# One-hot products on TensorE in place of a store and a gather for the last three tiles of a top-1 expert layer

## The edit

In the second FFN the rows of expert tiles 20, 21 and 22 are no longer stored and gathered. For the six pairs of one of these tiles and a token tile that can have tokens in it (13, 14, 15), VectorE scales a one-hot of the slot's lane by the router weight (`weights_by_token`), TensorE transposes it inside the loop, ScalarE copies it out of PSUM (`by_lane`), and behind the loop TensorE multiplies it by `ys` (`near_rows`). VectorE adds the three sums to `X` (`add_near`). The gathers of token tiles 12 to 15 wait for stores up to expert tile 19 only; slots beyond it are clamped to the last stored row, and their weight is zero (`far_w`). The adds of token tiles 0 to 9 are put inside the loop, up to two per expert tile. Two semaphores of the start are merged into one.

```diff
@@ -24,6 +24,12 @@
 NJ = NT + E - 1
 
 READY = [t + E for t in range(NT)]
+
+
+DIRECT = 3
+NEAR = NJ - DIRECT
+PAIRS = [(j, t) for j in range(NEAR, NJ) for t in range(j - E + 1, NT)]
+T_DIRECT = NT - DIRECT
 RING = 6
 HRING = 4
 W1C = F + FC
@@ -136,6 +142,11 @@
         ys = sb("ys", [P, NJ, H])
         yg = sb("yg", [P, NT, H])
 
+        in_tile = sb("in_tile", [P, len(PAIRS)])
+        by_token = sb("by_token", [P, len(PAIRS), P])
+        by_lane = sb("by_lane", [P, len(PAIRS), P])
+        far_w = sb("far_w", [P, DIRECT])
+
         decay_t = sb("decay_t", [P, 1])
         decay = sb("decay", [P, 1])
         decay_row = sb("decay_row", [P, SEQ])
@@ -181,17 +192,19 @@
 
         psRank, psRow = psV, psG
 
+        near_bank = [psD, psQ, psG]
+
         x_in, xt_in = sems("x_in", 3), sem("xt_in")
         w1_in, b2_in = sem("w1_in"), sem("b2_in")
         w2_in, aw_in, cst_in, half_in = sem("w2_in"), sem("aw_in"), sem("cst_in"), sem("half_in")
         order = sem("order")
-        iota_sb, nh_set, idle_sb = sem("iota_sb"), sem("nh_set"), sem("idle_sb")
+        pool_set, idle_sb = sem("pool_set"), sem("idle_sb")
 
         var_sb, rstd_sb = sems("var_sb", 3), sems("rstd_sb", 3)
         sum_sb = sem("sum_sb")
         xn_sb = sems("xn_sb", 2)
         xn1_sb = sem("xn1_sb")
-        xt_ps, xt_sb = sems("xt_ps", 3), sems("xt_sb", 3)
+        xt_ps, xt_sb = sems("xt_ps", 2), sems("xt_sb", 2)
         pow_sb, rw_ps, rw_sb = sem("pow_sb"), sem("rw_ps"), sem("rw_sb")
 
         logit_ps = sem("logit_ps")
@@ -206,6 +219,9 @@
         y_out = sems("y_out", NJ)
         yg_in = sems("yg_in", NT)
         add_sb, out_st = sem("add_sb"), sem("out_st")
+        by_token_sb, by_lane_sb = sem("by_token_sb"), sem("by_lane_sb")
+
+        direct_ps = sem("direct_ps")
 
         dt_sb, wo_sb, wr_ps = sem("dt_sb"), sem("wo_sb"), sem("wr_ps")
         v_ps, q_ps, g_ps, scan_sb, yq_sb = sem("v_ps"), sem("q_ps"), sem("g_ps"), sem("scan_sb"), sem("yq_sb")
@@ -253,7 +269,7 @@
             for g in range(NG):
                 store_xn(g)
 
-            for j in range(NJ):
+            for j in range(NEAR):
                 store_y(1, j)
             store_out(8, 12)
             store_out(12, 14)
@@ -293,16 +309,17 @@
 
             def gather_back(k, t0, t1):
                 for t in range(t0, t1):
-                    for j in range(READY[t - 1] if t else 0, READY[t]):
+                    ready = min(READY[t], NEAR) if k else READY[t]
+                    for j in range(READY[t - 1] if t else 0, ready):
                         pool.wait_ge(y_out[j], 16 * (k + 1))
-                    pool.indirect_dma_start(out=yg[:, t, :], out_offset=None, in_=y_dram[k][0:READY[t] * P, :],
+                    pool.indirect_dma_start(out=yg[:, t, :], out_offset=None, in_=y_dram[k][0:ready * P, :],
                                             in_offset=bass.IndirectOffsetOnAxis(ap=slot_row[:, t:t + 1], axis=0)
                                             ).then_inc(yg_in[t], 16)
 
-            nc.gpsimd.memset(neg_half[:, :], -0.5).then_inc(nh_set, 1)
+            nc.gpsimd.memset(neg_half[:, :], -0.5).then_inc(pool_set, 1)
             nc.gpsimd.iota(iota_tile[:, :, :], [[1, NJ], [0, NT]], channel_multiplier=0)
-            nc.gpsimd.iota(iota_lane[:, :, :], [[1, P], [0, TG]], channel_multiplier=0).then_inc(iota_sb, 1)
-            pool.wait_ge(nh_set, 1)
+            nc.gpsimd.iota(iota_lane[:, :, :], [[1, P], [0, TG]], channel_multiplier=0).then_inc(pool_set, 1)
+            pool.wait_ge(pool_set, 1)
             for g in range(NG):
                 rsqrt_x(0, g)
             gather(0)
@@ -430,6 +447,14 @@
             softmax_exp(1)
             for j in range(NJ):
                 hidden(1, j)
+                if j == 12:
+                    act.wait_ge(direct_ps, 1)
+                    nc.scalar.copy(by_lane[:, 0:3, :].rearrange("p n l -> p (n l)"), psD[:, 0:3 * P]
+                                   ).then_inc(by_lane_sb, 1)
+                if j == 14:
+                    act.wait_ge(direct_ps, 2)
+                    nc.scalar.copy(by_lane[:, 3:6, :].rearrange("p n l -> p (n l)"), psQ[:, 0:3 * P]
+                                   ).then_inc(by_lane_sb, 1)
                 if j == 21:
                     store_out(0, 4)
             store_out(4, 8)
@@ -499,6 +524,23 @@
                                             W2[:, bass.ds(e, 1), c * H:(c + 1) * H].rearrange("p e n -> p (e n)"),
                                             start=(c == 0), stop=(c == FC - 1))
                 last.then_inc(y_ps[k], 1)
+
+            def turn_weights(u):
+                for i in range(3 * u, 3 * u + 3):
+                    pe.wait_ge(by_token_sb, i + 1)
+                    last = nc.tensor.transpose((psD, psQ)[u][:, (i - 3 * u) * P:(i - 3 * u + 1) * P],
+                                               by_token[:, i, :], ident)
+                last.then_inc(direct_ps, 1)
+
+            def near_rows(j):
+
+                pe.wait_ge(y_sb[1], j + 1)
+                for i, (jj, t) in enumerate(PAIRS):
+                    if jj == j:
+                        last = nc.tensor.matmul(near_bank[t - T_DIRECT][:, 0:H], by_lane[:, i, :], ys[:, j, :],
+                                                start=(j == NEAR), stop=(j == t + E - 1))
+                        if j == t + E - 1:
+                            last.then_inc(direct_ps, 1)
 
             def start_ffn(k):
                 pe.wait_ge(exp_sb[k], 1)
@@ -655,6 +697,11 @@
             start_ffn(1)
             for j in range(NJ):
                 tile(1, j)
+                if j == 10 or j == 12:
+                    turn_weights((j - 10) // 2)
+            pe.wait_ge(by_lane_sb, 2)
+            for j in range(NEAR, NJ):
+                near_rows(j)
 
         @block.vector
         def _(dve):
@@ -762,7 +809,11 @@
                 counted = mark(v.scalar_tensor_tensor(past[:, :], opened[:, :, :].rearrange(flat),
                                                       CST[:, C_LANE:C_LANE + 1], CST[:, C_TURN:C_TURN + NT * E],
                                                       ALU.is_le, ALU.mult))
-                v.tensor_copy(slot_row[:, :], slot_i[:, :])
+                if k:
+
+                    v.tensor_scalar(slot_row[:, :], slot_i[:, :], NEAR * P - 1, None, ALU.min)
+                else:
+                    v.tensor_copy(slot_row[:, :], slot_i[:, :])
                 dve.wait_ge(order, counted)
                 counted = mark(v.tensor_reduce(past_n[:, :], past[:, :], AX_X, ALU.add))
                 dve.wait_ge(rstd_sb[2 * k], NG)
@@ -832,7 +883,30 @@
                     ln_aggr(1, t // TG)
 
             def combine_out(t):
-                combine(1, t).then_inc(add_sb, 1)
+                if t < T_DIRECT:
+                    combine(1, t).then_inc(add_sb, 1)
+                else:
+                    dve.wait_ge(yg_in[t], 32)
+                    v.scalar_tensor_tensor(X[:, t, 0:H], yg[:, t, :], far_w[:, t - T_DIRECT:t - T_DIRECT + 1],
+                                           X[:, t, 0:H], ALU.mult, ALU.add).then_inc(add_sb, 1)
+
+            def weigh_direct():
+
+                for i, (j, t) in enumerate(PAIRS):
+                    last = v.scalar_tensor_tensor(in_tile[:, i:i + 1], tile_i[:, t:t + 1], float(j), half_w[:, t:t + 1],
+                                                  ALU.is_equal, ALU.mult)
+                step(last)
+                step(v.scalar_tensor_tensor(far_w[:, :], tile_i[:, T_DIRECT:NT], float(NEAR), half_w[:, T_DIRECT:NT],
+                                            ALU.is_lt, ALU.mult))
+
+            def weights_by_token(i):
+                t = PAIRS[i][1]
+                v.tensor_scalar(by_token[:, i, :], lane_oh[:, t // TG, :, t % TG], in_tile[:, i:i + 1], None,
+                                ALU.mult).then_inc(by_token_sb, 1)
+
+            def add_near(t):
+                dve.wait_ge(direct_ps, 2 + t - T_DIRECT + 1)
+                return mark(v.tensor_tensor(X[:, t, 0:H], X[:, t, 0:H], near_bank[t - T_DIRECT][:, 0:H], ALU.add))
 
             def scan(b):
                 u = b % 2
@@ -910,7 +984,7 @@
             choose_first(0)
             chosen = choose_first(1)
             dve.wait_ge(half_in, 16)
-            dve.wait_ge(iota_sb, 1)
+            dve.wait_ge(pool_set, 2)
             routing(0, chosen)
 
             def prepare_decay():
@@ -973,11 +1047,22 @@
             dve.wait_ge(order, summed)
             routing(1, chosen)
             start_ffn(1)
+
+            done = {16: (0, 1), 17: (1, 2), 18: (2, 3), 19: (3, 4), 20: (4, 6), 21: (6, 8), 22: (8, 10)}
             for j in range(NJ):
                 tile(1, j)
-                if j >= 16:
-                    combine_out(j - 16)
-            for t in range(7, NT):
+                if j == 3:
+                    weigh_direct()
+                if 4 <= j < 4 + len(PAIRS):
+                    weights_by_token(j - 4)
```

(8 more changed lines are left out.)

## The computation

```python
def ffn(x):                                    # top-1 expert layer, E = 8, H = 128, F = 512
    probs = softmax(einsum('bsh,he->bse', x, w_router))
    sel = argmax(probs); wgt = probs[sel]
    out = 0
    for e in range(8):
        h = relu(x @ w1[e] + b1[e])
        out = out + ((sel == e) * wgt)[:, None] * (h @ w2[e] + b2[e])
    return out

x = x + 0.5 * ffn(layernorm(x))                # x: 4 x 512 x 128, f32
x = x + mixer(layernorm(x))                    # q, v, decaying scan over v, gate, output projection
x = x + 0.5 * ffn(layernorm(x))
```

## Baseline

| | us |
|---|---|
| median of 3 runs | 181.32 (181.25 to 181.41) |
| profiled execution, its own time | 181.04 |
| span of its trace | 179.1 |

### Profiler output for the unedited kernel

The page is one execution under the profiler, slowest core; times in us unless marked ns, Lnnn a source line. Parts: engine busy times, 40 slices in busy tenths (PEclk is TensorE's granted clock), DMA queues, the critical chain, the costliest instruction groups (busy, mean ns, idle before and its releaser), DMA issues.

```text
span 179.1 us, 4008 instructions
## 1 busy us (share of the span) xinstructions
PE 161.3 (90%) x1157; PEld 132.6 (74%) x1157; DVE 108.8 (61%) x417; ACT 88.2 (49%) x272; POOL 98.5 (55%) x117
## 2 busy tenths in 40 slices
PE   7899998999999699999999998998999999999400
PEld 2794454999999699946777783455999999999300
DVE  1747964445644487688798988974445544554520
ACT  3381341556556367852633456832565565665200
POOL 5440227777777758765234150427777777775420
PEclk9999999999999999999999999999999999999955
DMA  4999941223358531320000020112232359434460
GB/s 111 340 397 402 382 168 44 71 77 99 82 77 58 117 91 48 84 59 9 15 0 4 0 97 23 62 59 58 60 100 80 84 70 73 134 88 122 121 148 25
DMA packets 17332, 18.52 MB, mean 103 GB/s; under 512 B 2368, under 2 KB 12608, under 8 KB 17312
## 3 DMA queue, kind: packets, MB, share of 16 engines
q1 hardware_dynamic: 13040, 11.24, 18.9%
q0 software_dynamic: 2496, 5.12, 16.6%
q10 hardware_dynamic: 1776, 1.90, 3.0%
HBM read 12.09 MB, written 6.16 MB: 102 GB/s over the span
## 4 chain that ended last, share of the span: by engine, by line
PE 60%; POOL 13%; DMA 10%; issue 7%; DVE 4%; ACT 2%; SPq 0%; POOLq 0%; DVEq 0%
PE psH L488 15%; PE psY L498 14%; POOL xg L290 12%; DMA yg<-y_rows,slot_row 4%; PE psH L441 4%; PE psH L566 3%; DMA X<-x 2%; PE psT L480 2%; PE psV L532 2%; PE psD L549 2%; PE psV L441 2%; PE psQ L455 2%; PE psD L455 2%; ACT XN L367 2%; PE psQ L532 2%
## 5 line engine op out<-in xcount | busy, mean ns | idle before, releaser
L376 ACT ACTIVATE hid<-psH,w1c 128x128 f32<-128x128 f32 x184 | 52.5, 368 | 42.8 <-PE psH L488 42.8
L290 POOL DMA_INDIRECT xg<-xn_rows,row_of_slot x46 | 45.5, 989 | 25.2 <-issue 13.1
L488 PE MATMUL psH<-xgt,w1c 128*128 128x128 f32 x368 | 49.0, 276 | 0.1
L498 PE MATMUL psY<-W,hid 128*128 x352 | 46.6, 275 | 0.0
L488 PEld LDWEIGHTS psH<-xgt,w1c 128*128 128x128 f32 x368 | 44.7, 192 | 1.0 <-issue 1.0
L498 PEld LDWEIGHTS psY<-W,hid 128*128 128x128 f32 x352 | 42.8, 192 | 0.0
L298 POOL DMA_INDIRECT yg<-y_rows,slot_row x32 | 31.0, 969 | 15.1 <-DMA y_rows<-ys 8.2
L794 DVE COPY w1c<-W 128x516 f32 x46 | 20.0, 435 | 18.3 <-PE psH L488 9.3
L799 DVE TENSOR_TENSOR ys<-psY,B 128x128 f32<-128x128 f32 x44 | 12.8, 291 | 23.7 <-PE psY L498 22.5
L275 POOL TENSOR_TENSOR rstd<-vare,neg_half 128x4 f32<-128x4 f32 x12 | 12.6, 1050 | 21.6 <-DVE vare L693 21.6
L367 ACT ACTIVATE XN<-X,nmr,rstd 128x128 f32<-128x128 f32 x48 | 19.8, 484 | 7.4 <-POOL nmr L277 6.4
(11 more groups left out here) (142 smaller groups left out, 175.6 us busy)
## 6 DMA issues: line engine op xcount, KB each, us to landing
y_rows<-ys SPq DMA_DIRECT2D x46, 64.0 KB, 1.9
W<-w SPq DMA_DIRECT2D x1, 2064.0 KB, 12.1
W<-w SPq DMA_DIRECT2D x1, 2048.0 KB, 18.0
xn_rows<-XN ACTq DMA_DIRECT2D x4, 256.0 KB, 5.8
xn_rows<-XN SPq DMA_DIRECT2D x4, 256.0 KB, 2.4
xg<-xn_rows,row_of_slot POOLq DMA_INDIRECT x46, 2.7
X<-x SPq DMA_DIRECT2D x2, 256.0 KB, 4.4
X<-x SPq DMA_DIRECT2D x1, 512.0 KB, 6.0
```

Of the source, the lines that this page charges most:

```text
L290: pool.indirect_dma_start(out=xg[:, j, :], out_offset=None, in_=xn_dram[k], in_offset=bass.IndirectOffsetOnAxis(ap=row_of_slot[:, j:j + 1] ...
L376: nc.scalar.activation(hid[:, u, c * P:(c + 1) * P], psH[u][:, c * P:(c + 1) * P], ACT.Relu, bias=w1c[:, j % RING, F + c:F + c + 1]).then_ ...
L488: last = nc.tensor.matmul(psH[j % 2][:, c * P:(c + 1) * P], w1c[:, j % RING, c * P:(c + 1) * P], xgt[:, j % HRING, :], start=True, stop=True)
L498: last = nc.tensor.matmul(y_bank(j)[:, 0:H], hid[:, j % 2, c * P:(c + 1) * P], W2[:, bass.ds(e, 1), c * H:(c + 1) * H].rearrange("p e n -> ...
```

## Measured

Faster: a run takes 0.9% less time than it did.

| | before | after |
|---|---|---|
| median, us | 181.28 (180.47 to 182.05) | 179.64 (178.67 to 180.93) |
| ratio, 95% interval | | 0.991 (0.9881 to 0.9938) |
| profiled execution, us | 181.04 | 179.34 |
| span of its trace, us | 179.1 | 177.5 |

Both medians are of eight runs. The kernel became 1.64 us faster by the medians (1.1 to 2.2 us by the interval), and the two traces differ by the same 1.6 us.

The account below looks back on a forecast made before the run. The prediction took the end to hang on the last gather's landing, one add and the last output store. Landing 1.6 us earlier, less perhaps 0.3 us given back by the stores, it put 180.0 us, range 179.2 to 181.2 us.

Parts of the forecast that it names:

- The end hangs on the gather's landing, one add, and the last output store.: After the loop: last gather issued at 171.51 us, landing 2.84 us later, then one add releasing the last output store.
- The last of the gathers begins 2.1 us earlier.: GpSimd's gathers behind tile 19, back to back at 1.25 us: the last begins at 169.4 instead of 171.51 us.
- Six transposes in the loop cost 0.7 us.: TensorE's second FFN loop: six transposes at 0.11 us each cost about 0.7 us and shift everything behind them.
- The last gather lands at 172.8 us, 1.6 us earlier, and the stores give 0.3 us back.: After the loop: crowded last gather takes 3.4 us to land, 1.6 us gained; tighter output stores give back perhaps 0.3 us.
- The products behind the loop do not set the end, and the other engines have room.: Six products, 1.3 us together, end near 169.8 us, adds follow during gathers; VectorE's and ScalarE's extra work fits idle time.
- The way to the other side: Weight products and copies hold TensorE up in the loop, crowded gathers take 4.9 us; time about 181.8 us.

## Afterwards

### Why the predicted time was right and the path behind it was not

The predicted time of 180.0 us (range 179.2 to 181.2 us) held the measured 179.64 us, but the prediction named the wrong path to the end.

**The main cause.** The kernel ends when GpSimd's closing drain ends (the DRAIN is the instruction with which each engine's program closes), 6.4 us behind GpSimd's last instruction, and the change made that instruction end 1.59 us earlier: the last gather was issued until 172.45 us before and until 170.86 us after; the drain ended at 178.9 and 177.3 us; the time fell by 1.64 us. In six of seven traces (before, after and five variants) the drain ended 6.4 to 6.5 us behind GpSimd's last instruction and the span 0.2 to 0.3 us behind the drain; in the seventh SyncE, which issues the stores, came last. With three more operations of 3.23 us together behind the last gather, for which nothing waits, the kernel took 183.21 us, 3.6 us more than the changed kernel. With the last three gathers left out besides the adds of their rows, it took 176.62 us, 2.8 us less than with these adds alone left out (179.44 us).

**"The end hangs on the gather's landing, one add, and the last output store."** This step, on which the predicted sum was built, failed. With the last three adds freed of the gathered rows, SyncE was through its stores and waits 1.3 us earlier (175.0 against 176.3 us), and the time stayed at 179.44 us against 179.64 us. The step went wrong in the reading of the chain of waits: it follows work back from the last busy instruction, and the drain is an instruction of a sequencer that counts as no work. What could have been seen before the change is the distance: the last add ended at 174.72 us (174.37 + 0.35) and the span at 179.1 us, 4.4 us for a 64 KB store whose like landed in 1.7 us.

**"The last of the gathers begins 2.1 us earlier."** The mechanism was right, the size was 1.67 us (171.51 to 169.84 us). The four gathers did go back to back, at about 1.28 us each, against 1.25 us assumed. Most of the difference lies ahead of them: the gather of token tile 12 waited for tile 19's store until 165.99 us, where 165.6 us was assumed. That tile's bias add itself began 0.91 us later than before (162.85 to 163.76 us), not 0.7 us; 0.09 us of this is the second FFN's loop, which started that much later.

**"Six transposes in the loop cost 0.7 us."** Right for the transposes: they are two pieces of 0.33 us in TensorE's chain. With the gathers released but nothing added on the engines, GpSimd's last instruction ended 2.67 us earlier than before, counted from the start of the loop, and the kernel was 2.1 to 4.2 us faster; in the changed kernel it ended 1.68 us earlier. So the rest of the change cost 0.99 us there. With the products, but with all stores and waits as before, the kernel was 0.7 to 1.7 us slower than before; in that trace a store of 3.71 us held the last gathers up, so it doesn't give the price of the products alone.

**"The last gather lands at 172.8 us, 1.6 us earlier, and the stores give 0.3 us back."** This failed, without harm to the sum. It landed at 174.03 us, only 0.32 us earlier, since it took 4.19 us instead of the assumed 3.4 us and the 2.84 us of before. Had the end hung on it, the gain would have been about 0.3 us. The predicted gain of 1.3 us lay near the measured 1.64 us because the gather's earlier issue, which was foreseen, acts on the end through the drain in full, and the terms put behind it (the landing, the stores) act on nothing. That the time came out is partly luck: the earlier issue was taken 0.4 us too large, and the 0.8 us that the terms behind it were to take back did not count.

**"The products behind the loop do not set the end, and the other engines have room."** Right but for 0.17 us: the last of the six products ended at 169.89 us (169.28 + 0.61) and VectorE's first add from PSUM began at 170.21 us, while two gathers were in flight. A tile of the loop still took 1.89 us (0.11 + 0.89 + 0.89) beside VectorE's weight products of 0.28 us and ScalarE's two copies of 0.50 us, but for one: the `down` step at 135.36 us took 1.06 us in place of 0.89 us, just when VectorE had formed the weights and scaled the first one-hot in 0.40 us. It did so, with 1.05 to 1.08 us, in all five traces with the products and in neither of the two without. With the transposes' 0.66 us this is 0.83 us, about what tile 19's bias add lost. Which of VectorE's operations held it up wasn't tried.

**The way to the other side** (TensorE held up in the loop, and gathers of 4.9 us) did not come about: the loop lost no more than these 0.83 us, and a slow landing, of which 4.19 us is one, ends at SyncE's last store, behind which SyncE still waited 1.2 us for GpSimd.

The Trainium skill, "VectorE: DVE Perf Modes", section "The DRAIN you can't avoid", gives the runtime's own drains, in the preamble and postamble around a kernel, as a constant of about 12 ns on all five engines. SyncE's closing drain agrees in order of size (7 ns) and GpSimd's, 6.4 us behind its last instruction, does not; whether the page means these drains, which stand under a line of the kernel itself, no run shows, and for this kernel the measurement decides.

The last gather's row ended at 170.86 us, and its data landed at 174.03 us. That agrees with the Trainium skill, "Perfetto Trace Analysis", section "DMA Instruction — SWDGE (GPSIMD)", by which the profiler ends such a row when the last descriptor is written and not when the data has moved. The drain did not follow the landing: it ended 4.5 us behind the last one before and 3.3 us after, but 6.4 us behind the last instruction in both.

What stays open is what GpSimd does in those 6.4 us. No run had a GpSimd without gathers, so it isn't shown that the drain belongs to the gathers. Nor was the new place of the adds of token tiles 0 to 9 tried by itself; the release alone, with the adds where they were, was faster than before.

### What to carry to other kernels

Compare each engine's closing drain with the end of the span before believing the chain of waits: the chain stops at the last busy instruction, and here 4.4 us lay behind it, and with them the real limit. Where GpSimd issues the last gathers, ask whether the end of its last instruction counts rather than the landing; an engine with such a tail should get its last work early, and nothing should be put behind it. Once that tail is out of the way, the stores are next: with three gathers fewer SyncE came last, at 174.9 us.

### What the runs showed of the hardware

- GpSimd's closing drain ended 6.4 to 6.5 us behind its last instruction in six traces, be that instruction a gather or an operation on a 128x4 tile, and 6.2 us in the seventh (167.55 to 173.8 us), where SyncE came last. In the kernel after, VectorE's ended 0.05 us behind its last add and TensorE's 0.05 us behind its last matmul (169.94 and 169.89 us), ScalarE's took 0.15 us behind the issue of its last store, and SyncE's took 0.007 us.
- One gather of 64 KB took 2.4 to 4.9 us from issue to landing in one and the same stretch of the kernel after, and the store of a 64 KB tile of `ys` 1.5 to 5.0 us in its second FFN (1.5 to 3.9 us before); the 3.71 us above lie within that. Output stores were on the way at the same time (one was issued at 168.29 us in the kernel after); that they are the cause wasn't tried.
